# Transformer block with a chunked recurrence: the recurrence's input laid out by place in the run

### Which function is being tuned?

```python
x = x + attn(modulated_linear(x, cond), w_qkv, w_out)   # banded attention, window 128, 16 heads
xp = einsum('ntd,dh->nth', x, Wx) + b                   # the recurrence's input
def step(prev_h, xp_t):
    next_h = tanh(xp_t + prev_h @ Wh)
    return next_h, next_h
_, h = scan(step, cond, swapaxes(xp, 0, 1))
x = x + relu(h @ W1 + b1) @ W2 + b2                     # 512 -> 2048 -> 512
```

### Which lines change?

xp is stored as [place in the run][run] instead of token after token, so a step reads neighbouring elements. The eviction's destination is now a transposed view for the whole runs of a piece, and each eviction is divided at the bounds of the runs: 32 halo tokens into 2 + 30, the A item's 256 tokens into 255 + 1, the B item's 256 tokens into 4 + 250 + 2. A piece inside one run writes with the stride of a place; the full piece reads PSUM in order and writes each element one place (121 elements, 484 B) further on. The memset of what lies behind the last token becomes two.

```diff
-    xp_s, a = put("xp", [P, DC, RUN * (CHECKS + GROUPS)], a)
-    xp_by_run = xp_s[:, :, :].rearrange("p c (g j) -> p c j g", j=RUN)
+    xp_s, a = put("xp", [P, DC, RUN, CHECKS + GROUPS], a)
...
                     for c, src, tokens, to in parts_of:
-                        at = CHECKS * RUN + LEAD + to
-                        halo = to == 0
-                        last = nc.scalar.activation(
-                            xp_s[:, c, at:at + tokens], bank[:, src:src + tokens], ACT.Identity,
-                            bias=(bh_keep if halo else bh_T)[:, c:c + 1], scale=keep[:, 0:1] if halo else 1.0)
+                        at, end, halo = LEAD + to, LEAD + to + tokens, to == 0
+                        inner, outer = -(-at // RUN) * RUN, end // RUN * RUN
+                        for a, b in ((at, inner), (inner, outer), (outer, end)):
+                            if a == b:
+                                continue
+                            g, j = CHECKS + a // RUN, a % RUN
+                            span = bank[:, src + a - at:src + b - at]
+                            dst, span = (xp_s[:, c, :, g:g + (b - a) // RUN].rearrange("p j g -> p g j"),
+                                         span.rearrange("p (g j) -> p g j", j=RUN)) if (a, b) == (inner, outer) else \
+                                (xp_s[:, c, j:j + b - a, g], span)
+                            last = nc.scalar.activation(
+                                dst, span, ACT.Identity,
+                                bias=(bh_keep if halo else bh_T)[:, c:c + 1], scale=keep[:, 0:1] if halo else 1.0)
...
-                xp_first = xp_by_run[:, m, LEAD, CHECKS:N]
+                xp_first = xp_s[:, m, LEAD, CHECKS:N]
...
                 turn, place = divmod(LEAD + s, RUN)
-                return xp_by_run[:, :, place, turn + cols.start:turn + cols.stop]
+                return xp_s[:, :, place, turn + cols.start:turn + cols.stop]
...
-            nc.vector.memset(xp_s[:, :, CHECKS * RUN + LEAD + WARM + OWN:], 0.0).then_inc(start_set, 1)
+            last_of_all, place = divmod(LEAD + WARM + OWN, RUN)
+            nc.vector.memset(xp_s[:, :, place:RUN, CHECKS + last_of_all], 0.0)
+            nc.vector.memset(xp_s[:, :, :, CHECKS + last_of_all + 1:], 0.0).then_inc(start_set, 1)
...
-                            first = xp_by_run[:, m, 0, CHECKS + (LEAD + WARM) // RUN]
+                            first = xp_s[:, m, 0, CHECKS + (LEAD + WARM) // RUN]
```

### What does the profiler show before the change?

One profiled execution on the slowest core, in us unless ns is written; L12 is line 12 of the kernel. 1 busy time (PEld: TensorE's weight loads), 2 busy tenths in 40 slices (PEclk: granted clock), 3 DMA queues, 4 the chain that ended last, 5 costly groups with the idle time before them and its releaser, 6 DMA issues.

```text
span 384.9 us, 7107 instructions; the slowest of 8 cores (382.4 to 384.9 us)
## 1 busy us (share of the span) xinstructions
PE 363.5 (94%) x2710; PEld 322.4 (84%) x2710; DVE 248.1 (64%) x749; ACT 173.1 (45%) x592; POOL 45.5 (12%) x56
## 2 busy tenths in 40 slices
PE   1999989999999889999999999999999999999992
PEld 1699868797778669999999999999998888888871
DVE  0776687766888623888888888888878732333221
ACT  1655556244445425555455545554555333233210
POOL 2800182112222600000000000000000500000000
PEclk9999999999999998999999999999999999999998
DMA  6985000000029600940000000000001000000003
GB/s 174 317 177 133 3 1 2 0 2 2 2 44 301 205 2 2 273 166 1 2 0 3 2 0 3 2 0 3 0 2 24 6 0 2 0 0 3 0 4 112
DMA packets 11385, 18.97 MB, mean 49 GB/s; under 512 B 3952, under 2 KB 3952, under 8 KB 10832
## 3 DMA queue, kind: packets, MB, share of 16 engines
q1 hardware_dynamic: 10464, 17.66, 15.7%
q10 hardware_dynamic: 800, 0.53, 0.5%
q0 software_dynamic: 80, 0.26, 0.3%
HBM read 17.40 MB, written 1.05 MB: 48 GB/s over the span
## 4 chain that ended last, share of the span: by engine, by line
PE 83%; DVE 7%; ACT 3%; issue 3%; DMA 2%; ACTq 0%; DVEq 0%
PE ps L1452 26%; PE ps L1247 12%; PE ps L1248 11%; PE ps L1249 11%; PE ps L1457 8%; PE ps L1384 2%; ACT probs L761 2%; DMA x_nat<-xseq 2%; PE ps L1413 2%; PE ps L1440 1%; DVE row_max L979 1%; DVE ps L978 1%; PE ps L1326 1%; PE ps L1322 1%; DVE prev_T L1005 1%
## 5 line engine op out<-in xcount | busy, mean ns | idle before, releaser
L1452 PE MATMUL ps<-states,w_h_hi 128*128 128x228 f32 (+2 forms) x576 | 133.1, 329 | 0.0
L1457 PE MATMUL ps<-states,w_h_lo 128*128 128x114 f32 (+2 forms) x541 | 120.2, 223 | 0.0
L1452 PEld LDWEIGHTS ps<-states,w_h_hi 128*128 128x128 f32 x576 | 107.4, 191 | 4.8 <-DVE states L1054 0.5
L1457 PEld LDWEIGHTS ps<-states,w_h_lo 128*128 128x128 f32 x541 | 103.8, 192 | 0.0
L782 ACT ACTIVATE states<-pre 128x114 fp32r<-128x114 f32 (+2 forms) x144 | 42.4, 295 | 62.9 <-DVE pre L1047 60.4
L1041 DVE TENSOR_TENSOR pre<-ps,xp 128x114 f32<-128x114 f32 (+2 forms) x144 | 48.0, 354 | 10.9 <-PE ps L1457 10.9
L1054 DVE TENSOR_TENSOR states<-pre,states 128x114 fp32r<-128x114 f32 (+2 forms) x148 | 40.4, 273 | 14.5 <-ACT pre L785 10.4
L803 ACT ACTIVATE hid_tmp<-ps,b_T 128x206 f32<-128x206 f32 x32 | 16.9, 634 | 54.0 <-PE ps L1249 54.0
L785 ACT ACTIVATE pre<-pre 128x114 f32<-128x114 f32 (+2 forms) x144 | 40.6, 282 | 0.0
L761 ACT ACTIVATE probs<-ps,neg_max 128x128 f32<-128x128 f32 x68 | 24.0, 365 | 34.8 <-DVE neg_max L980 29.9
L1047 DVE TENSOR_TENSOR pre<-pre,ps 128x114 f32<-128x114 f32 (+2 forms) x144 | 38.6, 268 | 1.2
(11 more groups left out here) (207 smaller groups left out, 708.5 us busy)
## 6 DMA issues: line engine op xcount, KB each, us to landing
w_raw<-w SPq DMA_DIRECT2D x8, 1024.0 KB, 13.8
stage_probs<-w_cond SPq DMA_DIRECT2D x4, 256.0 KB, 8.0
stage_own<-w_qkv SPq DMA_DIRECT2D x1, 1024.0 KB, 10.0
stage_q<-w_qkv SPq DMA_DIRECT2D x1, 1024.0 KB, 12.7
stage_v<-w_qkv SPq DMA_DIRECT2D x1, 1024.0 KB, 15.3
stage_probs<-w_out SPq DMA_DIRECT2D x8, 128.0 KB, 4.1
stage_own<-w_x SPq DMA_DIRECT2D x1, 1024.0 KB, 8.4
w_h_raw<-w_h SPq DMA_DIRECT2D x1, 1024.0 KB, 6.5
```

Of the source, the lines that this page charges most:

```text
L1452: nc.tensor.matmul(sums[m][:, :, cols], w_h_hi[:, k, m * P:(m + 1) * P], state(s, k, slice(0, 2), cols), start=(taken[m] == 0 and not lo_w ...
L1457: last = nc.tensor.matmul(sums[m][:, 0, cols], w_h_lo_sb[:, k, m * P:(m + 1) * P], state(s, k, 0, cols), start=False, stop=(taken[m] == DC))
```

### How long did it take before?

| | before |
|---|---|
| time, median of 3 | 386.75 us (386.57 to 400.3) |
| profiled execution, its own time | 386.68 us |
| span of its slowest core | 384.9 us (cores 382.4 to 384.9) |
| busy: PE / PEld / DVE / ACT / POOL | 94% / 84% / 64% / 45% / 12% |
| chain that ended last | PE 83%, DVE 7%, ACT 3%, issue 3%, DMA 2% |
| recurrence, 152.70 to 290.00 us | PE 137.30, DVE 115.61, ACT 75.32 us busy, granted clock 1.00 |

### Faster or slower?

The edit saved 1.4% of the run time.

The changed kernel took 0.9856 of the time before (95% interval 0.9829 to 0.9883), which is 386.75 x 0.0144 = 5.6 us less; its profiled execution took 380.67 us against 386.68. The prediction said 3.0 us less. Executions of the changed kernel in which cores of one die showed a granted clock of 0.82 to 0.92 took up to 426.12 us, and the ratio leaves such executions of both kernels out.

The account below looks back on a forecast made before the run. The prediction took the recurrence as nearly bound by PE, with short waits for states in each step. Its terms: 386.75 - 5.5 (recurrence) + 1.0 (handover) + 1.5 (A evictions) = 383.7 us, range 380.0 to 387.2.

Parts of the forecast that it names:

- What binds the recurrence: Recurrence, 137 us: not quite bound by PE, which waits about 0.15 us at each step's start and again before chunk 1's product.
- The 86 ns belong to the stride: DVE in the recurrence: add_xp takes 354 ns, add_rest of the same shape 268; the 86 ns put down to xp's stride.
- The gain per step: Recurrence: 0.13 to 0.20 us saved a step, times 35, 4.5 to 7 us, taken as 5.5.
- the prediction's own mechanism: DVE's queue: three add_xp before chunk 0's state_rest come 0.26 us earlier in all; PE gives back little more than 0.15.
- The handover from the evictions to the recurrence: B evictions grow from 0.47 to about 1.15 us; chunk 3's first state over 1 us later, PE waits some 1 us.
- The evictions during attention (the A items): Four A evictions, each some 0.8 us longer, share ACT with the softmax; estimated 1.5 us on the path.
- the case that the stride costs nothing: Recurrence: add_xp's 86 ns belong to other operands, steps stay at 3.88 us, longer evictions paid in full, 389.5 us.

### Why was the prediction right in direction and too small?

The main cause of the measured 5.6 us is that add_xp, the DVE addition of the recurrence's input, reads neighbouring elements: 271 ns instead of 354. With that read alone changed in the old kernel the time fell by 7.1 us (ratio 0.9817); with the read made strided again in the changed kernel it was 0.7 us over the kernel before (1.0018). It pays because PE waits twice in each step for states that DVE releases, though its busy share is 94%; the step fell from 3.87 to 3.67 us.

- **What binds the recurrence: right in the main.** The prediction found a short wait of PE at the start of each step and another ahead of the product that needs chunk 1's state, 0.15 us each by its estimate. The weight loads show them: in the mean 0.16 and 0.09 us. The first stands not ahead of the step's first product, as the prediction has it, but of the second: the first takes only the rounded state, and its load goes out at 208.29 us, 0.33 us ahead of the load at 208.62 that waits for chunk 0's state_rest (the DVE operation that gives a state's low part to the next step).
- **The 86 ns belong to the stride: right.** The median of add_xp is 269 ns with neighbouring reads in the old kernel and 355 ns with strided reads in the changed one. The Trainium skill, SBUF — State Buffer, section on the DMA port swizzle ("Door 1"), in its note on cachelines, says that fp32 elements up to four apart (16 bytes) can be strided over for free and that each access on a new line pays; xp's elements stood 20 bytes apart, and the trace agrees: 114 elements cost 83 ns more. No run here tried a stride from two to four.
- **The gain per step: a step that failed, and the size was partly luck.** The prediction let only the first wait come back, because PE had "little more than 0.15 us to give back", and counted the three add_xp that stand in DVE's queue ahead of chunk 0's state_rest. The fourth, chunk 3's, stands between the state_rest of chunk 0 and that of chunk 1, and its 86 ns move the second wait. With the first three short and the fourth long the recurrence was 3.7 us shorter than before (time 4.7 us less), with all four 6.8 us (time 7.1 us less); the second wait was 0.14 us a step in the one and 0.05 in the other. So the prediction's own mechanism was worth 3.7 us, not the 5.5 charged for it, and the part that it left out 3.1 us: two errors that partly cancel. The fourth alone brought nothing (ratio 0.9996), since then chunk 1's tanh on ACT arrives as late as DVE does. The term measured 6.8 us, within the 4.5 to 7 us stated and above the 5.5 taken.
- **The handover from the evictions to the recurrence: right place, cost far too high.** The prediction let chunk 3's first state come over 1 us later and PE wait some 1 us. It came 0.23 us later (1.64 us after step 1's first product, before 1.41), and the recurrence with strided reads and the new evictions was 0.2 us longer than before. Two reasons, both in the trace: the three pieces of an eviction overlap, 0.90 us for means of 268, 730 and 238 ns that add up to 1.24, where the estimate was about 1.15 (its own 0.7 and twice 0.2 give 1.1); and each first tanh reads contiguously now (291 and 274 ns at the median for 394 and 376), which gives 0.2 us back.
- **The evictions during attention (the A items): the term most in error.** Charged 0.8 us each and 1.5 us on the path; measured 0.5 us each (on core 2 0.75 us before, 1.26 after, for the first) and 0.26 us on the path. The first of them held the softmax back by 0.24 us: from its start to the first exponential 0.89 us before, 1.13 after. Here are the kernel before and then the changed one, ACT's timeline on core 2:

```profile
123.28 0.38 ACT L709 ACTIVATE xp<-ps,bh_keep,keep 128x32 f32<-128x32 f32 x1 [0.99 <-PE ps L1262]
...
124.17 0.37 ACT L761 ACTIVATE probs<-ps,neg_max 128x128 f32<-128x128 f32 x1
```

```profile
123.49 0.65 ACT L716 ACTIVATE xp<-ps,bh_keep,keep 128x2 f32<-128x2 f32 x2 [0.99 <-PE ps L1271]
124.01 0.74 ACT L716 ACTIVATE xp<-ps,bh_T 128x255 f32<-128x255 f32 x2
124.62 0.38 ACT L768 ACTIVATE probs<-ps,neg_max 128x128 f32<-128x128 f32 x1
```

The other three add next to nothing: from the first A eviction to step 1's first product it is 150.50 - 123.28 = 27.22 us on core 2 before and 150.95 - 123.49 = 27.46 after, 0.24 more in all. The other cores show the same difference, 0.26 us, where cores of the same clock are compared. The mean start of step 1 is later by 0.8 us after the change, but most of that is not the evictions' doing: more cores, 5 of 8 for 3 of 8, had products at the lower of two clock levels (1.2 instead of 2.4 GHz for some 3 us, which takes 1.5 us more) in this one profiled execution. With the evictions as before and only add_xp changed, the mean start varied from 149.5 to 150.6 us too.

The terms, then: forecast -5.5 + 1.0 + 1.5 = -3.0 us; measured -6.8 + 0.2 + 0.3 = -6.3 us, against -5.6 (4.5 to 6.6 less) by the ratio. The costs, charged 2.5 us and measured 0.5, miss by 2 us; the gain misses by 1.3 us the same way. The time that the prediction gives for the case that the stride costs nothing, 389.5 us, is 0.2 us over its own terms (386.75 + 1.0 + 1.5 = 389.25).

### What carries over to other kernels?

When a recurrence looks bound by PE, compare the distances of the weight loads at the step's start with those in its middle: what is over is a wait, though busy time hides it. The idle time of the weight loads hints at it on the page, 4.8 us before and 0.2 after:

```profile
L1452 PEld LDWEIGHTS ps<-states,w_h_hi 128*128 128x128 f32 x576 | 107.4, 191 | 4.8 <-DVE states L1054 0.5
```

```profile
L1461 PEld LDWEIGHTS ps<-states,w_h_hi 128*128 128x128 f32 x576 | 107.4, 191 | 0.2 <-DVE states L1061 0.2
```

For each such wait list all that stands in the releasing engine's queue ahead of the release, the operations between two releases too, and the other engine that could hold it. A shorter operation is worth its time only while its queue is the later of the two, so the parts of a change don't add up (3.1 us of recurrence for chunk 3's operation beside the others, nothing alone). To price a term ahead of such a stretch, measure from a fixed event to a fixed event on cores of the same granted clock, not by mean start times. Short pieces of a divided instruction cost less than their durations say, as they overlap (here 0.90 us for durations of 1.24); read the span of all pieces.

### What was not expected of the hardware?

A write by ACT to places 484 bytes apart costs about as much an element as one with a stride of five elements: 730 ns for 250 elements here, 634 ns for 206 with stride five in the kernel before, against 470 for 256 in a row. Pieces of one to four elements show 238 to 268 ns each (365 ns for the two-element piece that takes its scale from SBUF as well), but three pieces with a full one of 250 among them are over in 0.90 us, so the two short ones add only 0.17 us to the 0.73 of the full one. And the DVE copy of ten columns for the test states, whose source is one broadcast element, fell only from 201 to 181 ns when its destination became contiguous.
